# Ten filler products of TensorE left out of a two-layer cross-attention and feed-forward kernel

## The chip, the cores and the metric

The kernel runs on the eight cores of one Trainium2 chip, each with its own rows. The metric is the device time of one execution in microseconds (us), which is that of the slowest core; lower is better.

## The reference

The input x is (2, 2048, 512), the context (2, 154, 256). Four residual steps follow each other, each on the layer norm of x (all in float32):

```python
x = x + L0_xattn(layernorm(x), ctx)   # 16 heads of 32: softmax(Q K^T / sqrt(32)) V, then Wo
x = x + L0_ffn(layernorm(x))          # h = relu(x W_fc^T)^2 (2048 wide), y = h W_proj^T,
                                      # then five steps of a spiking neuron on y: spikes / 5
x = x + L1_xattn(layernorm(x), ctx)   # one head: softmax((x Wq + bq)(ctx Wk + bk)^T)(ctx Wv + bv)
x = x + L1_ffn(layernorm(x))          # (x CB^T) * (SCB / 127) + bias
```

## The kernel before

Each core takes 512 of the 4096 rows, as four row tiles t of 128. Rows are normalised, turned on TensorE (a transpose against the identity) and multiplied by weights that stream in through a ring of seven raw buffers.

To keep precision, a product is done as three: each operand is split into a high part (a cast to fp32r by ScalarE, names ending in _hi) and a low part (the difference, by VectorE for activations and GpSimd for weights, names ending in _lo). `split_matmul` (L172 to L174) issues hi by hi, lo by hi and hi by lo into the same PSUM bank.

Each engine runs a list of steps written out by hand, in order: ORDER_PE for TensorE, ORDER_ACT for ScalarE, ORDER_DVE for VectorE, ORDER_POOL for GpSimd. A step waits for semaphores and then issues its instructions; an engine never passes a step that waits. The steps that matter here:

- `warm(n)`: n products of ones at the very beginning (L885). They are not touched.
- `hidden(f, k)` and `project(f, t)`: the first feed-forward layer, 16 hidden tiles f. hidden accumulates over k in psum_q or psum_o; ScalarE takes the relu (L620), VectorE the square (L789), then both split it. project adds hidden tile f for row tile t into psum_rows; it waits for the low half of the tile (L685) and of its weight (L456).
- `neurons` (VectorE, L804): ten steps per row tile on psum_rows, started by the last projection of that tile.
- `turn_c(t)`, `scores1(t)`, `turn_p(t)`, `values(t)`: the second attention. turn_c turns the normalised rows (L1073), ScalarE and VectorE split them (L630, L821), scores1 multiplies them by the folded keys (14 products of 154 columns into psum_q), VectorE takes the maximum (L829), ScalarE the exponential with its running sum (L639, two records, the second is the read of the sum), turn_p turns the probabilities (L1095, into psum_o), again split by ScalarE and VectorE, values multiplies them by the values, and VectorE adds the result to the rows (`middle`, L843).
- `turn_d(t)`, `linear(t)`: the last layer norm's rows are turned and multiplied by CB; VectorE adds, and the rows are stored tile by tile. The last tile is done in two halves of 256 columns.
- `keep_busy(n)`: n products of a 128x128 matrix of ones with itself, into the bank that turn_d uses later:

```python
def keep_busy(n):

    for _ in range(n):
        nc.tensor.matmul(psum_turn["d"][:, 0:P], ones[:], ones[:], start=True, stop=True)
```

Its product (L1124) has plain float32 operands, and the profile shows two weight loads and two matmul records for each. The step has no wait and no semaphore, and nobody reads what it writes. ORDER_PE holds five such steps: one product behind hidden (7, 1), one behind hidden (9, 1), six behind scores1(0), one between turn_c(3) and values(1), and one between turn_p(3) and turn_d(0).

Of the kernel before, what the change touches and what calls it, by code (L numbers as in the profile page):

```python
# [43 lines left out]
for _f in range(NF):  # L44
# [30 lines left out]
    ("hidden", 3, 3), ("project", 0, 2), ("project", 1, 2), ("hidden", 4, 3), ("hidden", 5, 0), ("project", 0, 3),  # L75
    ("hidden", 5, 1), ("hidden", 5, 2), ("project", 2, 2), ("hidden", 5, 3), ("hidden", 6, 0), ("project", 2, 0),
    ("hidden", 6, 1), ("project", 1, 1), ("hidden", 6, 2), ("hidden", 6, 3), ("project", 2, 1), ("project", 3, 0),
    ("project", 1, 3), ("project", 2, 3), ("project", 4, 0), ("hidden", 7, 0), ("hidden", 7, 1), ("keep_busy", 1),
    ("project", 3, 2), ("hidden", 7, 2), ("project", 3, 1), ("hidden", 7, 3), ("project", 4, 2), ("hidden", 8, 0),
    ("project", 5, 2), ("hidden", 8, 1), ("project", 3, 3), ("project", 5, 0), ("hidden", 8, 2), ("project", 4, 1),  # L80
    ("project", 6, 2), ("project", 4, 3), ("hidden", 8, 3), ("hidden", 9, 0), ("project", 5, 1), ("hidden", 9, 1),
    ("keep_busy", 1), ("project", 6, 0), ("hidden", 9, 2), ("project", 5, 3), ("hidden", 9, 3), ("hidden", 10, 0),
    ("project", 6, 1), ("project", 7, 0), ("project", 6, 3), ("project", 7, 1), ("hidden", 10, 1), ("hidden", 11, 0),
    ("hidden", 11, 1), ("hidden", 10, 2), ("hidden", 10, 3), ("project", 7, 2), ("project", 7, 3), ("hidden", 11, 2),
    ("project", 8, 0), ("hidden", 11, 3), ("hidden", 12, 0), ("hidden", 12, 1), ("hidden", 12, 2), ("hidden", 12, 3),
# [5 lines left out]
    ("project", 15, 1), ("project", 10, 2), ("project", 11, 2), ("project", 8, 3), ("project", 12, 2),  # L91
    ("project", 13, 2), ("project", 14, 2), ("project", 15, 2), ("project", 9, 3), ("turn_c", 0), ("project", 10, 3),
    ("project", 11, 3), ("project", 12, 3), ("project", 13, 3), ("project", 14, 3), ("project", 15, 3), ("turn_c", 1),
    ("scores1", 0), ("keep_busy", 6), ("turn_p", 0), ("scores1", 1), ("turn_c", 2), ("values", 0), ("turn_p", 1),
    ("scores1", 2), ("turn_c", 3), ("keep_busy", 1), ("values", 1), ("turn_p", 2), ("scores1", 3), ("values", 2),
    ("turn_p", 3), ("keep_busy", 1), ("turn_d", 0), ("values", 3), ("turn_d", 1), ("linear", 0), ("turn_d", 2),
    ("linear", 1), ("turn_d", 3), ("linear", 2), ("linear", 3), ("linear", 3, 1)]
ORDER_ACT = [("table",), ("rows_hi", "a", 0), ("rows_hi", "a", 1), ("w_hi", 0), ("keys_hi", 0, 0), ("keys_hi", 0, 1),
    ("rows_hi", "a", 2), ("w_hi", 1), ("first_q_hi", 0), ("rows_hi", "a", 3), ("keys_hi", 1, 0), ("w_hi", 2),
# [1065 lines left out]
```

## Time and profile before

| | us |
|---|---|
| median of three runs | 205.96 |
| lowest and highest run | 204.29, 206.08 |
| profiled execution, its own time | 206.31 |
| its span on the slowest core (core 5) | 204.6 |
| spans of all cores | 201.7 to 204.6 |
| TensorE matmul busy, core 5 | 197.0 |
| VectorE, GpSimd, ScalarE busy, core 5 | 123.6, 110.7, 92.3 |

The span reaches from a core's first to its last instruction. Times in the views count from its start. Matmuls are pipelined, so their rows overlap and their ends are modelled; the chain gives each the part by which it moved the end. A weight load (PEld) runs ahead of its product and is where a wait of TensorE shows first.

### The profile page before, as it was taken

What the parts mean: (1) busy time and instruction counts of PE and PEld (TensorE: products, weight loads), DVE (VectorE), ACT (ScalarE), POOL (GpSimd) and SP (SyncE); (2) the same over time, 40 slices, a digit from 0 to 9 for tenths busy, and PEclk for the clock granted to TensorE, in tenths of its full rate; (3) what the DMA queues carried; (4) which work ended last, traced back from release to release, by engine and by line L of the source; (5) the groups of instructions that cost most, each with busy time, mean ns of one, the idle gap of its engine ahead of it and who ended that gap; (6) DMA issues with size and microseconds to landing.
All of it is one profiled execution on the core that took longest, in us unless ns stands there. A gap on an engine that the chain in (4) does not pass through costs nothing.

```text
span 204.6 us, 3988 instructions; the slowest of 8 cores (201.7 to 204.6 us)
## 1 busy us (share of the span) xinstructions
PE 197.0 (96%) x1080; PEld 157.4 (77%) x1080; DVE 123.6 (60%) x244; ACT 92.3 (45%) x260; POOL 110.7 (54%) x133
## 2 busy tenths in 40 slices
PE   7779999999999999999999999999999999999994
PEld 7679757759647769988788888887887888887884
DVE  2765558579643398650679035424266999988652
ACT  2246889999724213563754334545215011442210
POOL 2453898587660233739947454749910085446620
PEclk9969999999999999999999999999999999999999
DMA  7899523084030010234835326271000000000005
GB/s 144 228 325 200 166 66 90 3 258 205 3 68 35 13 43 0 63 94 121 220 79 151 103 77 173 54 262 53 0 0 6 0 0 0 0 5 0 0 12 197
DMA packets 11173, 17.98 MB, mean 88 GB/s; under 512 B 1296, under 2 KB 4240, under 8 KB 11024
## 3 DMA queue, kind: packets, MB, share of 16 engines
q1 hardware_dynamic: 11152, 17.73, 31.1%
q8 instruction: 10, 0.16, 0.3%
q14 instruction: 11, 0.09, 0.1%
HBM read 16.68 MB, written 1.05 MB: 87 GB/s over the span
## 4 chain that ended last, share of the span: by engine, by line
PE 92%; DMA 4%; SPq 1%; DVE 1%; issue 0%; DVEq 0%
PE psum_rows L172 12%; PE psum_rows L174 11%; PE psum_rows L173 11%; PE psum_q L172 7%; PE psum_q L174 6%; PE psum_q L173 6%; PE psum_tr L972 5%; PE psum_rows L960 5%; PE psum_o L172 4%; DMA wk_sb<-wk 4%; PE psum_o L173 4%; PE psum_o L174 4%; PE psum_o L985 2%; PE psum_o L982 2%; PE psum_q L1020 2%; PE psum_tr L1073 2%
## 5 line engine op out<-in xcount | busy, mean ns | idle before, releaser
L456 POOL TENSOR_TENSOR pr_lo<-raw,pr_hi 128x512 fp32r<-128x512 f32 x16 | 21.7, 1365 | 19.0 <-ACT pr_hi L548 19.0
L456 POOL TENSOR_TENSOR fc_lo<-raw,fc_hi 128x512 fp32r<-128x512 f32 x16 | 22.1, 1389 | 12.9 <-ACT fc_hi L548 12.9
L603 ACT ACTIVATE exps<-psum_rows,minus_max 128x154 f32<-128x154 f32 x64 | 24.2, 404 | 3.4 <-DVE minus_max L729 3.0
L172 PE MATMUL psum_rows<-pr_hi,h_hi 128*128 128x512 f32 x64 | 25.4, 397 | 0.0
L173 PE MATMUL psum_rows<-pr_lo,h_hi 128*128 128x512 f32 x64 | 25.0, 390 | 0.0
L174 PE MATMUL psum_rows<-pr_hi,h_lo 128*128 128x512 f32 x64 | 25.0, 390 | 0.0
L685 DVE TENSOR_TENSOR h_lo<-hidden_rows,h_hi 128x512 fp32r<-128x512 f32 x16 | 17.9, 1128 | 9.1 <-ACT h_hi L626 9.1
L462 POOL TENSOR_SCALAR var_eps<-mean_var 128x1 f32<-128x1 f32 x16 | 4.1, 256 | 32.0 <-DVE mean_var L664 31.9
L498 POOL TENSOR_TENSOR probs<-exps,inv_sum 128x512 f32<-128x512 f32 x16 | 16.7, 1042 | 7.8 <-DVE inv_sum L716 7.5
L789 DVE SCALAR_TENSOR_TENSOR hidden_rows<-psum_q,hidden_rows 128x512 f32<-128x512 f32 x8 | 5.5, 690 | 18.9 <-ACT hidden_rows L620 18.9
L630 ACT CAST xt_hi<-psum_tr 128x512 fp32r<-128x512 f32 x8 | 4.7, 587 | 26.2 <-PE psum_tr L1073 26.2
L804 DVE SCALAR_TENSOR_TENSOR x_rows<-psum_rows,x_rows 128x256 f32<-128x256 f32 x40 | 14.0, 414 | 1.1 <-PE psum_rows L174 1.1
L172 PEld LDWEIGHTS psum_rows<-pr_hi,h_hi 128*128 128x128 f32 x64 | 12.0, 188 | 2.9 <-issue 0.3
L174 PEld LDWEIGHTS psum_rows<-pr_hi,h_lo 128*128 128x128 f32 x64 | 12.0, 188 | 2.6
L603 ACT ACTIVATION_READ_ACCUMULATOR exps<-psum_rows,minus_max 128x1 f32 x64 | 14.0, 219 | 0.0
L173 PEld LDWEIGHTS psum_rows<-pr_lo,h_hi 128*128 128x128 f32 x64 | 12.0, 188 | 2.6
L729 DVE TENSOR_REDUCE minus_max<-psum_rows 128x4 f32<-128x616 f32 x16 | 12.4, 793 | 2.7 <-PE psum_rows L960 2.5
L548 ACT CAST pr_hi<-raw 128x512 fp32r<-128x512 f32 x16 | 9.7, 620 | 9.2 <-PE psum_rows L174 9.2
L620 ACT ACTIVATE hidden_rows<-psum_q 128x512 f32<-128x512 f32 x8 | 4.8, 599 | 19.3 <-PE psum_q L174 19.3
L172 PE MATMUL psum_q<-xt_hi,fc_hi 128*128 128x512 f32 (+1 forms) x36 | 13.5, 375 | 0.0
L172 PE MATMUL psum_o<-xt_hi,fc_hi 128*128 128x512 f32 (+1 forms) x36 | 13.4, 373 | 0.0
L174 PE MATMUL psum_q<-xt_hi,fc_lo 128*128 128x512 f32 (+1 forms) x36 | 13.3, 371 | 0.0
(185 smaller groups left out, 529.9 us busy)
## 6 DMA issues: line engine op xcount, KB each, us to landing
raw<-weights SPq DMA_DIRECT2D x44, 256.0 KB, 3.0
x_rows<-x SPq DMA_DIRECT2D x4, 256.0 KB, 4.2
wv_sb<-wv SPq DMA_DIRECT2D x2, 512.0 KB, 7.6
wq_sb<-wq SPq DMA_DIRECT2D x1, 1024.0 KB, 8.6
out<-x_rows SPq DMA_DIRECT2D x3, 256.0 KB, 2.9
wk_sb<-wk SPq DMA_DIRECT2D x1, 512.0 KB, 5.7
wk_sb<-wk SPq DMA_DIRECT2D x1, 384.0 KB, 7.8
bv_rows<-bv SPq DMA_DIRECT2D x1, 256.0 KB, 7.6
```

The costliest lines, as they stand in the source:

```text
L172: nc.tensor.matmul(out, stat[0], mov[0], start=start, stop=False)
L173: nc.tensor.matmul(out, stat[0], mov[1], start=False, stop=False)
L174: return nc.tensor.matmul(out, stat[1], mov[0], start=False, stop=stop)
L456: nc.gpsimd.tensor_tensor(lo, raw[:, j % RAW_RING], hi.bitcast(F32), ALU.subtract).then_inc(w_lo_done, 1)
L498: nc.gpsimd.tensor_tensor(first, tile[:, :, 0:P], scale.to_broadcast([P, GH, P]), ALU.mult)
L548: nc.scalar.copy(weight(j)[0], raw[:, j % RAW_RING]).then_inc(w_hi_done, 1)
L603: ins = nc.scalar.activation(exps[:, s % 2, h * CTX:(h + 1) * CTX], score_slot(s)[:, h // 2, (h % 2) * CTX:(h % 2 + 1) * CTX], ACT.Exp, bi ...
L685: nc.vector.tensor_tensor(to, source, hi.bitcast(F32), ALU.subtract).then_inc(done, 1)
L729: nc.vector.tensor_reduce(minus_max[:, s], score_slot(s).rearrange("p a (h c) -> p a h c", h=2), AX_X, ALU.max, negate=True).then_inc(max_ ...
L804: nc.vector.scalar_tensor_tensor(out=x_rows[:, t, cols], in0=psum_rows[:, t, cols], scalar=thresholds[n], in1=x_rows[:, t, cols], op0=ALU. ...
L960: mm = nc.tensor.matmul(score_slot(s)[:, two], q[half, g % 2, rows], k[half, g].rearrange("p a n -> p (a n)"), start=(step == 0), stop=(st ...
L972: mm = nc.tensor.transpose(bank(("p", g, b))[0:SIZE[b], t * P:(t + 1) * P], probs[:, g % 2, t, tile_of_keys(b)], ident[:])
```

## The change

The five keep_busy steps, ten products in all, are taken out of ORDER_PE. All other steps stay, in the same order.

```diff
-    ("project", 1, 3), ("project", 2, 3), ("project", 4, 0), ("hidden", 7, 0), ("hidden", 7, 1), ("keep_busy", 1),
+    ("project", 1, 3), ("project", 2, 3), ("project", 4, 0), ("hidden", 7, 0), ("hidden", 7, 1), 
     ("project", 3, 2), ("hidden", 7, 2), ("project", 3, 1), ("hidden", 7, 3), ("project", 4, 2), ("hidden", 8, 0),
...
-    ("keep_busy", 1), ("project", 6, 0), ("hidden", 9, 2), ("project", 5, 3), ("hidden", 9, 3), ("hidden", 10, 0),
+    ("project", 6, 0), ("hidden", 9, 2), ("project", 5, 3), ("hidden", 9, 3), ("hidden", 10, 0),
...
-    ("scores1", 0), ("keep_busy", 6), ("turn_p", 0), ("scores1", 1), ("turn_c", 2), ("values", 0), ("turn_p", 1),
-    ("scores1", 2), ("turn_c", 3), ("keep_busy", 1), ("values", 1), ("turn_p", 2), ("scores1", 3), ("values", 2),
-    ("turn_p", 3), ("keep_busy", 1), ("turn_d", 0), ("values", 3), ("turn_d", 1), ("linear", 0), ("turn_d", 2),
+    ("scores1", 0), ("turn_p", 0), ("scores1", 1), ("turn_c", 2), ("values", 0), ("turn_p", 1),
+    ("scores1", 2), ("turn_c", 3), ("values", 1), ("turn_p", 2), ("scores1", 3), ("values", 2),
+    ("turn_p", 3), ("turn_d", 0), ("values", 3), ("turn_d", 1), ("linear", 0), ("turn_d", 2),
```

## Rows read from the trace of the kernel before

**Rows 1.** The page, part 1: busy us, share of span, instructions.
```profile
PE 197.0 (96%) x1080; PEld 157.4 (77%) x1080; DVE 123.6 (60%) x244; ACT 92.3 (45%) x260; POOL 110.7 (54%) x133
```

**Rows 2.** The chain in order of time: start, us, engine and line.
```profile
112.49 0.22 PE psum_tr L1124 x2
...
125.17 0.22 PE psum_tr L1124 x2
...
173.63 1.38 PE psum_tr L1124 x12
175.01 0.39 PE psum_o L1095 x2
...
181.54 0.22 PE psum_tr L1124 x2
...
186.57 0.68 DVE x_rows L843
187.30 0.43 DVE pt_lo L821
```

**Rows 3.** Timeline of TensorE around 112 us: start, us, instruction, count.
```profile
112.09 0.40 PE L174 MATMUL psum_q<-xt_hi,fc_lo 128*128 128x512 f32 x1
112.33 0.38 PE L1124 MATMUL psum_tr<-ones 128*128 128x128 f32 x2
...
112.78 0.39 PE L173 MATMUL psum_rows<-pr_lo,h_hi 128*128 128x512 f32 x1
```

**Rows 4.** Stretch of 110 to 157: us, TensorE busy, granted clock, DMA.
```profile
110.00:157.00 47.00, 47.00 (x206) 1.00 0.30 86
```

**Rows 5.** Timeline of ScalarE, 171 to 190: the reads of softmax sums.
```profile
174.53 0.19 ACT L639 ACTIVATION_READ_ACCUMULATOR probs<-psum_q,minus_max 128x1 f32 x1
...
178.31 0.20 ACT L639 ACTIVATION_READ_ACCUMULATOR probs<-psum_q,minus_max 128x1 f32 x1
```

**Rows 6.** Timeline of TensorE's weight loads; in brackets the idle time before one.
```profile
122.68 0.19 PEld L172 LDWEIGHTS psum_q<-xt_hi,fc_hi 128*128 128x128 f32 x1
...
174.95 0.21 PEld L1095 LDWEIGHTS psum_o<-ident,probs 128*77 128x77 f32 x2
...
178.73 0.21 PEld L1095 LDWEIGHTS psum_o<-ident,probs 128*77 128x77 f32 x2 [0.32 <-issue]
...
183.23 0.19 PEld L172 LDWEIGHTS psum_q<-m_hi,xt_hi 128*128 128x128 f32 x1
```

**Rows 7.** Timeline of VectorE, 154 to 184: the first two with idle time.
```profile
157.74 3.41 DVE L804 SCALAR_TENSOR_TENSOR x_rows<-psum_rows,x_rows 128x256 f32<-128x256 f32 x10 [1.13 <-PE psum_rows L174]
...
179.31 0.75 DVE L843 SCALAR_TENSOR_TENSOR x_rows<-psum_rows,inv_sum,x_rows 128x512 f32<-128x512 f32 x1 [0.39 <-issue]
...
182.32 0.69 DVE L821 TENSOR_TENSOR xt_lo<-psum_tr,xt_hi 128x512 fp32r<-128x512 f32 x1 [0.50 <-ACT xt_hi L630]
```

**Rows 8.** Timelines of ScalarE and GpSimd, 119 to 123.
```profile
119.02 0.62 ACT L548 CAST pr_hi<-raw 128x512 fp32r<-128x512 f32 x1 [1.76 <-PE psum_rows L174]
...
121.03 1.29 POOL L456 TENSOR_TENSOR fc_lo<-raw,fc_hi 128x512 fp32r<-128x512 f32 x1
```

**Rows 9.** Stretches of the opening, core 1: TensorE busy, granted clock, DMA.
```profile
8.00:10.00 2.00, 1.48 (x12) 1.00 0.95 260
10.00:12.00 2.00, 0.41 (x3) 1.00 0.95 289
```

**Rows 10.** The same stretches of core 5, and the next.
```profile
8.00:10.00 2.00, 1.47 (x12) 1.00 0.92 266
10.00:12.00 2.00, 0.41 (x3) 0.99 1.05 315
12.00:14.00 2.00, 2.00 (x11) 0.50 1.05 320
```

**Rows 11.** Cores: span and mean granted clock of TensorE.
```profile
core 1: 203.0 us, clock 1.000
...
core 5: 204.6 us, clock 0.992
```

## The prediction, made before the change was run

> **What bounds the kernel now.** I read the page first. TensorE's matmul row is busy for 197.0 of 204.6 us, and no other engine passes 124 us [rows 1]. That share proves little by itself, since the ten products that go are themselves part of it: a busy engine may be busy with filler. So I read the chain that ended last next, in order of time, and looked only for the line of the ones (L1124) in it [rows 2]. Its entries are what stood on the path in this execution by the profiler's account; each product of ones is two records, so "x12" is the six of the second softmax stage. Four of the five places appear: 0.22 us at 112.49, 0.22 at 125.17, 1.38 at 173.63 and 0.22 at 181.54. The fifth, before the first transpose of the last layer norm, is absent: at 186.57 the chain runs through VectorE (the residual L843, then the low half of the turned probabilities L821).
>
> The chain, however, goes back through the engine's own previous instruction when nothing else was later by the record. It cannot say what would be late next once that instruction is gone. For this I took the timelines: at each place, when the thing for which the instruction behind the ones waits was finished, and how long a weight load behind a true wait takes to start. One clean case gives that delay. ScalarE's read of the softmax sum for row tile 1 runs 178.31 to 178.51 [rows 5], TensorE's load for the transpose of these probabilities starts at 178.73 after a marked idle time [rows 6]: 0.22 us from the end of the releaser to the load.
>
> **The change part by part.** It takes out ten products (20 weight loads, 20 matmul records). They wait for nothing but a constant, signal nobody, and write a bank that the next transposes overwrite; no other engine, no DMA and no queue sees them go except through TensorE's own times. Nothing is added.
>
> The two between the products of the hidden layer. TensorE steps there at 0.23 us per 512-column product. The last hidden product starts at 112.09, the ones at 112.33, the second product of the next step at 112.78 [rows 3]: 0.69 us for what takes two steps, 0.46, without the ones. So one product of ones costs 0.23 here, as the chain has it within rounding (0.22 [rows 2]); the second place repeats the pattern. TensorE is busy for all 47.00 us from 110 to 157 [rows 4], so both count, 0.44 us together, provided that nothing else holds the later products in place. The tightest weight is that of hidden tile 9: its low half on GpSimd runs 121.03 to 122.32 [rows 8], the load that needs it starts at 122.68 [rows 6]: 0.36 us behind, only 0.14 more than the bare delay. Were that weight fixed in time, the first place would give 0.14 and not 0.22. But GpSimd's turn comes behind ScalarE's conversion at 119.02, and that one waited 1.76 us for a projection of TensorE to free its buffer [rows 8]. It moves with TensorE. I take the full 0.44; the bounds are 0 and 0.46.
>
> From there the saving has to reach the tail. VectorE's spiking-neuron chain starts at 157.74, after 1.13 us of waiting for TensorE, and shows no idle time again until 179.31 [rows 7]. Its start is released by TensorE, so it begins 0.44 us earlier and carries the whole tail along.
>
> The six behind the first scores. They stand from 173.63 to 175.01 in the chain [rows 2]. What follows them is the transpose of the probabilities of row tile 0, and these are ready when ScalarE's accumulator read ends: 174.53 plus 0.19, 174.72 [rows 5]. With the delay of 0.22 the load could start at 174.94; it starts at 174.95 [rows 6]. The six products fill a wait for VectorE's maximum and ScalarE's exponential almost to the nanosecond. Taken out, they leave about 1.38 us of idle TensorE and gain 0.01, which I count as 0. If that cover were gone they would be worth their 1.38.
>
> The one at 181.54. Without it the product of values for tile 1 runs 0.22 us earlier. Behind that stand the scores of row tile 3, whose load starts at 183.23 [rows 6]; they need VectorE's low half of the turned rows, 182.32 to 183.01 [rows 7], plus 0.22: 183.23 again. The transpose that feeds VectorE there stands ahead of the ones in TensorE's order and isn't moved by them. 0 (at most 0.22).
>
> The one before the last transposes. Here the chain runs through VectorE from 186.57 on, and the values of tile 3 behind the ones wait for VectorE until 187.73 [rows 2]; the idle time only grows. 0 (at most 0.22).
>
> Sum: 0.22 + 0.22 + 0 + 0 + 0 = 0.44 us. The profiled execution took 206.31 us (its span of 204.6 and 1.7 around it), so it would take 205.87. The median of the runs shown lies 0.35 lower; on that footing I predict 205.96 - 0.44 = **205.5 us**.
>
> **The clock.** The ones have a second effect that the sum leaves out: they keep TensorE active. The trace holds one fall of the granted clock. On core 5 TensorE had been busy for 1.47 us of the stretch 8 to 10 and for 0.41 of 10 to 12; from 12 to 14 its clock is 0.50, the lower level of 1.2 GHz instead of 2.4 [rows 10]. Core 1 had the same, 1.48 and 0.41, and stayed at 1.00 [rows 9]. The same activity went ahead of a fall on one core and of none on another. Behind the change the quietest place of the tail holds the 1.38 us that the six ones leave, with products back to back on either side [rows 2]; in the opening the empty parts of these two stretches come to 2.12 us. That is why the forecast keeps the clock at full speed, and why a fall stays among the rivals with a good chance. The Trainium skill, "TensorE: Matmul & The Clock Gate", Part 1, speaks against the change: "the default state is throttled, and activity releases the throttle". The fall on core 5 agrees with that; what a gap of 1.38 us does no row here shows. Part 4 of the same page adds that transposes don't count as busy in the same way; the work directly behind the gap is a transpose of 0.39 us [rows 2], so by that rule the quiet place would be longer by that and the last of the rivals below likelier than I hold it; no row here shows it.
>
> **Rivals.**
> - All ten on the path: 0.22 x 4 + 1.38 = 2.26 us, 203.7 us. The chain of the profile speaks for it in four places, the delay of 0.22 us against it [rows 2, 5, 6].
> - The two early ones are covered as well, by weights that don't move with TensorE: 206.0 us. The 0.36 us at hidden tile 9 speaks for it, the released conversion at 119.02 against it [rows 6, 8].
> - Slower: the clock falls in the gap behind the first scores. The price is the difference of the two cores that were alike until the fall, 204.6 less 203.0, 1.6 us [rows 11]. It decides only where the slowest core falls: a core at 203.0 that loses 1.6 merely draws level with core 5, which already paid in the opening. If core 5 itself falls again, 205.96 - 0.44 + 1.6 = 207.1 us; with a second fall in the next quiet place, where VectorE holds the values of tile 3 until 187.73 [rows 2], 208.7. This is the mechanism of the rule quoted above.
> - The change doing nothing at all can be left out: the products are plain entries of TensorE's order.
>
> **How the numbers follow.** A change of this kernel is told from none at about 1%, 2.1 us: faster is below 203.9, slower above 208.0. Forecast 0.62; all ten 0.08; early ones covered 0.08; clock 0.20, of which 0.06 with more than one fall; 0.02 left for what I don't see. The runs before reach from 204.29 to 206.08, so even the forecast with a quick run gives 204.29 - 0.44 = 203.85. The range goes from the rival with all ten, 203.7, to one fall on the slowest core, 207.1. Faster by over 1%: 0.07, nearly all from the first rival. Slower by over 1%: 0.06. The same: 0.87.
>
> **What the changed profile would show.** The steps at 112 and 125 close up to 0.23 us. TensorE gets a new idle time of some 1.3 us ahead of the transpose L1095 of tile 0, released by ScalarE, and one of about 0.7 ahead of the values of tile 3, released by VectorE. VectorE's first neuron starts 0.44 us earlier in relation to the end of the opening, and the distance from it to the last output product stays as it is. The granted clock stays 1.00 from 20 us on. The forecast is wrong if that distance shrinks by over 0.3 us (ones on the path), if the start doesn't move (weights hold it), or if the clock rows show 0.50 anywhere behind 170 us.

## The result: slower by 4.8%, and the profile after

The changed kernel takes 215.34 us (median of four runs, 215.25 to 215.57) against 205.74 (median of four, 204.29 to 206.08). The ratio is 1.048, with a 95% interval of 1.042 to 1.054. The forecast was 205.5, its range ended at 207.1. The comparison that makes these ratios leaves out executions in which one die is longer than the other at a lower clock; here the clock itself is the matter, so the granted clocks of all executions are used below, save one of the kernel before (231.25 us, four cores of one die at 0.82 to 0.89), and a kernel that has no ratio is told by its times.

The cores come first, because the kernel is as long as its slowest one (span, mean granted clock):

```profile
core 0: 212.7 us, clock 0.936
core 1: 202.0 us, clock 1.000
core 2: 211.8 us, clock 0.944
core 3: 211.5 us, clock 0.944
core 4: 213.6 us, clock 0.936
core 5: 213.7 us, clock 0.936
core 6: 212.9 us, clock 0.936
core 7: 201.3 us, clock 1.000
```

Two cores, 1 and 7, are quicker than before; core 1 had 203.0 [rows 11]. The other six are about ten microseconds longer at a lower mean clock. Over the four runs it is 24 of 32 cores. So the change did two things, and the two kinds of core show them apart.

The page of the slowest core, part 1 and the clock of part 2 (40 slices of 5.3 us, tenths of full speed):

```profile
PE 205.7 (96%) x1060; PEld 164.8 (77%) x1060; DVE 123.8 (58%) x244; ACT 92.1 (43%) x260; POOL 110.6 (52%) x133
PEclk9999999999999999999999999999999975555799
```

TensorE has twenty records fewer than in [rows 1] and is 8.7 us longer busy: the same products took longer. Stretches of core 5 (us, TensorE busy, clock, DMA):

```profile
170.00:172.00 2.00, 1.42 (x13) 1.00 0.00 0
172.00:174.00 2.00, 1.24 (x8) 0.84 0.00 0
174.00:176.00 2.00, 2.00 (x11) 0.50 0.00 0
...
194.00:198.00 4.00, 4.00 (x12) 0.50 0.00 0
198.00:202.00 4.00, 4.00 (x16) 0.67 0.00 0
202.00:206.00 4.00, 4.00 (x22) 1.00 0.00 0
```

and of core 1 in the same execution:

```profile
170.00:172.00 2.00, 1.18 (x11) 1.00 0.00 0
172.00:174.00 2.00, 1.47 (x13) 1.00 0.00 0
174.00:176.00 2.00, 2.00 (x15) 1.00 0.00 0
```

Both cores were empty for about 1.35 us of the four from 170 to 174. On core 5 the clock goes to its lower level, 1.2 GHz, and stays there for some 27 us; on core 1 it doesn't. This is the lower-clock stretch of [rows 10], but behind another gap and eight times as long.

What it costs is seen in the steps of TensorE on core 5, here at full clock and at half clock (start, us):

```profile
170.02 0.28 PE L172 MATMUL psum_q<-m_hi,xt_hi 128*128 128x154 f32 x1
170.13 0.28 PE L173 MATMUL psum_q<-m_lo,xt_hi 128*128 128x154 f32 x1
...
172.76 0.41 PE L1095 MATMUL psum_o<-ident,probs 128*77 128x128 f32 x2 [1.34 <-ACT probs L639]
...
173.58 0.42 PE L173 MATMUL psum_q<-m_lo,xt_hi 128*128 128x154 f32 x1
173.79 0.42 PE L174 MATMUL psum_q<-m_hi,xt_lo 128*128 128x154 f32 x1
...
177.42 0.63 PE L174 MATMUL psum_rows<-v_hi,pt_lo 77*128 77x512 f32 x1
177.85 0.63 PE L172 MATMUL psum_rows<-v_hi,pt_hi 77*128 77x512 f32 x1
...
200.14 0.63 PE L173 MATMUL psum_rows<-cb_lo,xt_hi 128*128 128x512 f32 x1
200.56 0.44 PE L174 MATMUL psum_rows<-cb_hi,xt_lo 128*128 128x512 f32 x1
200.84 0.39 PE L172 MATMUL psum_rows<-cb_hi,xt_hi 128*128 128x512 f32 x1
201.07 0.39 PE L173 MATMUL psum_rows<-cb_lo,xt_hi 128*128 128x512 f32 x1
```

The scores step at 0.11 us per product before the fall and at 0.21 behind it; the 512-column products at 0.43 instead of 0.23. The clock comes back at 200.6, in the ninth product of `linear`. Between lie some 39 products of scores (0.10 lost on each, 3.9 us), 24 of the values (0.20, 4.8) and eight of linear (1.6); what is left, some 1 us of the fall's price below, is put down to the transposes and the waits behind them and isn't split up.

The way on VectorE gives the whole of it. On core 5 and then on core 1 of the changed kernel, the first neuron step and the last output step:

```profile
155.53 3.40 DVE L804 SCALAR_TENSOR_TENSOR x_rows<-psum_rows,x_rows 128x256 f32<-128x256 f32 x10 [1.14 <-PE psum_rows L174]
...
211.08 0.42 DVE L850 SCALAR_TENSOR_TENSOR x_rows<-x_rows,psum_q 128x256 f32<-128x256 f32 x1 [0.98 <-PE psum_q L174]
```

```profile
155.28 3.41 DVE L804 SCALAR_TENSOR_TENSOR x_rows<-psum_rows,x_rows 128x256 f32<-128x256 f32 x10 [1.13 <-PE psum_rows L174]
...
199.50 0.42 DVE L850 SCALAR_TENSOR_TENSOR x_rows<-x_rows,psum_q 128x256 f32<-128x256 f32 x1 [0.98 <-PE psum_q L174]
```

That is 55.55 us where the clock fell and 44.22 where it held; before it is 44.36 to 44.41 on all eight cores. Against core 1's 44.22 the fall costs 11.3 us on the three cores at half clock for some 27 us (0, 5 and 6), and 9.7 to 9.8 on the three at half clock for some 24 (2, 3 and 4; tails of 53.90 to 53.99). Core 4 had fallen for 3.4 us in the opening as well.

### The profile page after: what moved, and what is told of

Its sections match the earlier page's. It is cut to its first block, busy times and chain, and to the rows that moved or that the text cites. A ratio compares the mean times of both kernels' runs of the same rounds, so it can differ in the third digit from the quotient of the medians.

```text
span 213.7 us, 3948 instructions; the slowest of 8 cores (201.3 to 213.7 us)
## 1 busy us (share of the span) xinstructions
PE 205.7 (96%) x1060; PEld 164.8 (77%) x1060; DVE 123.8 (58%) x244; ACT 92.1 (43%) x260; POOL 110.6 (52%) x133
## 4 chain that ended last, share of the span: by engine, by line
PE 85%; DVE 4%; issue 4%; DMA 3%; SPq 1%; ACT 0%; DVEq 0%; ACTq 0%
PE psum_rows L172 10%; PE psum_rows L173 10%; PE psum_rows L174 10%; PE psum_q L172 6%; PE psum_q L174 6%; PE psum_q L173 6%; PE psum_tr L972 5%; PE psum_rows L960 4%; PE psum_o L172 4%; PE psum_o L173 4%; PE psum_o L174 3%; DMA wk_sb<-wk 3%; DVE x_rows L804 3%; PE psum_o L985 2%; PE psum_o L982 2%
## 5 line engine op out<-in xcount | busy, mean ns | idle before, releaser
L173 PE MATMUL psum_o<-xt_lo,fc_hi 128*128 128x512 f32 (+1 forms) x36 | 13.3, 370 | 0.0
L173 PE MATMUL psum_q<-xt_lo,fc_hi 128*128 128x512 f32 (+1 forms) x36 | 13.3, 370 | 0.0
```

Source lines behind the costliest of these rows:

```text
L173: nc.tensor.matmul(out, stat[0], mov[1], start=False, stop=False)
```

## The experiments

The first four share one set of runs of before (median 205.95), the last four another (205.77). "Tail" is the way from the first neuron step to the last output step on one core, "feed-forward" that from the first square to the first neuron step; both come from VectorE's timeline. The steps are named as in the order lists; only ORDER_PE is changed unless said otherwise. The edits show only the steps that change, not the whole lines.

**Only the six kept.**

```diff
 # the changed kernel, with
-    ("scores1", 0), ("turn_p", 0),
+    ("scores1", 0), ("keep_busy", 6), ("turn_p", 0),
```

> Only the six ones behind the first scores are kept, the four single ones are gone. Theory (the gap behind the first scores alone lets the clock fall, the singles are only time): granted clock 1.00 on all cores behind 170 us, the way from the first square to the first neuron step shorter by 0.44 us as in the changed kernel (71.67 to 71.23), the tail behind it shorter by 0.1 to 0.3, so some 0.6 us or 0.3% faster than before, about 205.1 against 205.7. Rival (the whole tail has become too quiet, the singles at 181 and 186 count too): the clock falls on some cores at 185 to 190, and the time is 207 us or more.

Measured: 205.04 us (median of twelve), ratio to before 0.9955 (0.9920 to 0.9989). No core shows a mean clock below 0.992 in any of the runs. The one at 0.992 in the profiled run fell in the opening, as in [rows 10]; six others at 0.992 are in runs without a profile. In that opening core 4 fell behind a wait of 1.49 us for a DMA, and core 6 held its clock behind one of 1.95 (core 4, then core 6):

```profile
11.03 0.82 PE L894 MATMUL psum_rows<-ctx_sb,wk_sb 128*128 128x154 f32 x4 [1.49 <-DMA wk_sb<-wk]
...
11.94 0.76 PE L894 MATMUL psum_rows<-ctx_sb,wk_sb 128*128 128x154 f32 x4 [1.95 <-DMA wk_sb<-wk]
```

Core 0 of this kernel, VectorE's first square, first neuron step and last output step:

```profile
83.57 0.69 DVE L789 SCALAR_TENSOR_TENSOR hidden_rows<-psum_o,hidden_rows 128x512 f32<-128x512 f32 x1 [1.59 <-ACT hidden_rows L620]
...
154.78 3.41 DVE L804 SCALAR_TENSOR_TENSOR x_rows<-psum_rows,x_rows 128x256 f32<-128x256 f32 x10 [1.13 <-PE psum_rows L174]
...
199.15 0.42 DVE L850 SCALAR_TENSOR_TENSOR x_rows<-x_rows,psum_q 128x256 f32<-128x256 f32 x1 [0.97 <-PE psum_q L174]
```

The feed-forward way is 71.21 to 71.24 on all cores (before: 71.66 to 71.69), so the two early singles are worth 0.44 us. The tail is 44.34 to 44.40: the two late singles are worth nothing by themselves, and the 0.1 to 0.3 us expected of them didn't come. The tail without the singles isn't too quiet; the rival falls.

**Only the six out.**

```diff
 # the kernel before, with
-    ("scores1", 0), ("keep_busy", 6), ("turn_p", 0),
+    ("scores1", 0), ("turn_p", 0),
```

> Only the six are left out, the four singles stay. Theory (the gap of the six alone): the clock goes to 0.50 at 172 to 176 us on most cores as in the changed kernel, and the time is that of the changed kernel plus the 0.44 us of the two early singles, 215.5 to 216. Rival (all ten together are needed for it): the clock holds, 205.7.

Measured: 215.43 us, the median of six runs from 213.55 to 216.35, with cores at a low clock in each, 32 of 48 in all. The six alone make the fall. Something unforeseen is in it. Cores 0 and 2 of the profiled run:

```profile
core 0: 206.8 us, clock 0.975
...
core 2: 212.0 us, clock 0.943
```

Both fell at about 174, but core 0 came back early (its stretches):

```profile
172.00:174.00 2.00, 0.95 (x9) 0.99 0.00 0
174.00:176.00 2.00, 2.00 (x12) 0.50 0.03 8
...
182.00:184.00 2.00, 2.00 (x11) 0.50 0.00 0
184.00:186.00 2.00, 2.00 (x13) 0.95 0.00 0
```

It was at the lower level for some 10 us, not 24, and its tail of 48.54 is 4.3 us longer than on the four cores that held the clock (44.20 to 44.24); that of core 2, 54.19, is 10.0 longer. Three of the four cores that fell came back there, behind a single one between turn_c (3) and values (1); in the changed kernel, which lacks it, none did. Over all six runs 17 of the 32 have a mean clock of 0.967 to 0.975, near core 0's, and none of the 24 of the changed kernel is above 0.944. That the single product is what brought them back is likely by this, but wasn't tried alone.

**Three of the six.**

```diff
-    ("scores1", 0), ("keep_busy", 6), ("turn_p", 0),
+    ("scores1", 0), ("keep_busy", 3), ("turn_p", 0),
```

> Three of the six, singles kept: a gap of some 0.7 us behind three products instead of 1.38 us. Theory (it is the quietness of that place, by degrees): with half the gap left fewer cores fall or none, between 205.7 us with no core and 215.5 with some cores; the six would then hold more than is needed. Rival (any idle time there lets it fall): most cores at 0.50 from 172 to 176 us, 215.5.

Measured: 204.96 us (ten runs), ratio 0.997 (0.993 to 1.001). No core fell in the tail of the profiled run, and none has a mean clock below 0.992 in any run; where four cores at 0.992 in the other runs fell isn't known. The tail is 44.18 to 44.22, some 0.18 shorter than before.

**Transposes in place of the six.**

```diff
-    ("scores1", 0), ("keep_busy", 6), ("turn_p", 0),
+    ("scores1", 0), ("keep_turning", 12), ("turn_p", 0),
...
+        def keep_turning(n):
+            for _ in range(n):
+                nc.tensor.transpose(psum_turn["d"][:, 0:P], ones[:], ident[:])
```

> The six products of ones are replaced by twelve transposes of a matrix of ones (one record each, some 0.11 us, 1.3 us in all), singles kept. The rule that transposes do not count as activity: the clock falls to 0.50 at 172 to 176 us on most cores, 215.5 to 216 us. Rival (any busy TensorE holds the clock): 1.00 throughout, 205.7 us.

Measured: 205.05 us (ten runs), ratio 0.9955 (0.9919 to 0.9992). The gap is filled by twelve transposes,

```profile
172.73 1.49 PE L1129 MATMUL psum_tr<-ident,ones 128*128 128x128 f32 x12
174.24 0.41 PE L1095 MATMUL psum_o<-ident,probs 128*77 128x128 f32 x2
```

and the clock stays at 1.00 on all cores behind them. In this place they hold it as the six ones do; how little is enough there, a later run shows.

**A block of ones behind the place of the fall.**

```diff
 # the changed kernel, with
-    ("scores1", 0), ("turn_p", 0), ("scores1", 1), ("turn_c", 2),
+    ("scores1", 0), ("turn_p", 0), ("scores1", 1), ("keep_busy", 16), ("turn_c", 2),
```

> The changed kernel (no ones in the gap) with sixteen ones behind the scores of row tile 1, right behind the place where the clock falls. At full clock they are 16 x 0.23 = 3.7 us of pure filler, at half clock some 6.8. Theory (how long a fall lasts is set by how dense the work behind it is): the cores that fall come back to 1.00 by the end of the block, around 182 us, not at 198 to 200, and the time is 209 to 213, less than the changed kernel although it has 3.7 us more work. Rival (a fall in this place lasts its 24 to 27 us whatever follows): 0.50 up to 198 us, 215.3 + 6.8 = 222.

Measured: 210.87 us (210.42 to 212.41), ratio to before 1.025 (1.020 to 1.030), so 4.5 us less than the changed kernel with sixteen useless products more. Six of eight cores fell in the profiled run, four for 3.4 us and two for 6.8. Core 4 is one of the two:

```profile
172.00:174.00 2.00, 1.57 (x9) 0.72 0.04 8
174.00:176.00 2.00, 2.00 (x10) 0.50 0.00 0
176.00:178.00 2.00, 2.00 (x11) 0.50 0.00 0
178.00:180.00 2.00, 2.00 (x12) 0.57 0.00 0
180.00:182.00 2.00, 2.00 (x18) 1.00 0.00 0
```

The tail is 47.78 and 47.79 on the two cores that held the clock, 49.37 to 49.49 after 3.4 us at half clock and 51.07 to 51.09 after 6.8: a fall of 3.4 us costs 1.6 to 1.7 us here too. So the length of a fall, and with it its price, isn't fixed by the place: it depends on the work that follows.

**The six, and four more ones in the opening.**

```diff
 # the kernel with only the six kept, with
-    ("turn", "a", 1), ("warm", 1), ("keys", 0),
+    ("turn", "a", 1), ("warm", 5), ("keys", 0),
```

> The kernel with only the six kept, and four more ones in the opening ahead of the first keys, where TensorE waits for a DMA and one core fell for 3.4 us in the profile of before. Theory (the same quietness makes the fall in the opening, and with it the spread of runs between 204.2 and 206): no core at 0.50 in the first 20 us, runs of 203.6 to 204.4 without the upper group, 0.7 to 1.0% under before. Rival (the ones end before the DMA lands, or delay the keys where it lands early): the same 205.0 as with the six alone, falls as often.

Measured: 204.31 us (six runs, 203.97 to 204.53), ratio 0.9927 (0.9900 to 0.9955). No core is below 0.998 in any of the 48 core runs; of the sixteen runs of the kernel before beside it (without that of 231.25 us), nine had a core at 0.99 and took 205.7 to 206.3, and the seven without took 204.5 to 205.2.

**Three, and the four in the opening.**

```diff
 # the kernel above, with
-    ("scores1", 0), ("keep_busy", 6), ("turn_p", 0),
+    ("scores1", 0), ("keep_busy", 3), ("turn_p", 0),
```

> As the one before with three ones in the gap instead of six. Theory: three hold the clock as they did with the singles, and the tail is 0.17 us shorter, as it was with three and the singles (44.38 to 44.20 from the first neuron to the last step): 203.4 to 204.2. Rival (without the singles three are too few): 0.50 behind 172 us on some cores, 213 to 216.

Measured: 204.10 us (203.64 to 204.21), ratio 0.9916 (0.9886 to 0.9946). No core is below 0.998 here either (48 core runs), so three in the gap hold the clock. It is the lowest median here, though the interval overlaps that of the six. Its opening on core 4, where the DMA still lands 1.59 us late:

```profile
8.97 1.28 PE L885 MATMUL psum_o<-ones 128*128 128x128 f32 x10
11.84 0.77 PE L894 MATMUL psum_rows<-ctx_sb,wk_sb 128*128 128x154 f32 x4 [1.59 <-DMA wk_sb<-wk]
```

**One of the six.**

```diff
 # the kernel before, with
-    ("scores1", 0), ("keep_busy", 6), ("turn_p", 0),
+    ("scores1", 0), ("keep_busy", 1), ("turn_p", 0),
```

> One of the six, the four singles kept: 1.15 us of the gap stay empty. Theory by degrees: between three (no fall in ten runs) and none (falls in every run); a few cores fall in some runs, median 205 to 215. Rival (any product in the gap is enough): no core falls, 205.0. The other way round (one is as none): most runs 213 to 216.

Measured: 205.00 us (ten runs, 204.06 to 207.75), ratio 0.997 (0.994 to 1.000). The gap is still there,

```profile
172.77 0.42 PE L1124 MATMUL psum_tr<-ones 128*128 128x128 f32 x2
174.28 0.41 PE L1095 MATMUL psum_o<-ident,probs 128*77 128x128 f32 x2 [1.08 <-ACT probs L639]
```

1.08 us of it instead of 1.34, and in the profiled run all cores hold the clock behind 170 us. In the other runs four cores have a mean clock of 0.992 and one, in the run of 207.75, of 0.982; where they fell isn't known, as these runs have no profile. Five of eighty is no more than in the kernel before beside it, where ten of 128 are at 0.99.

## Why the prediction was wrong

The sum was nearly right (0.44 us forecast, some 0.6 on the cores that held the clock), the clock wasn't, and the clock is some twenty times the sum. The prediction's own last sign of being wrong, 0.50 behind 170 us, is what came.

- The two early singles, 0.44 us: right. The feed-forward way went from 71.67 to 71.24 on core 5 and by as much on each other core. The three steps at 112 us close up as they should: a hidden product at 111.72 is followed by the projection at 111.96. The weight of hidden tile 9 moved with TensorE; that rival is out.
- The two late singles at 0: right, shown by the run with only the six kept.
- The six at 0.01: the size was off. Their removal shortens the tail by some 0.17 us where the clock holds (44.22 on core 1 of the changed kernel, 44.18 to 44.22 with three kept). The load of the transpose behind them does start about when it did, 17.20 to 17.22 us behind the first neuron step with six and 17.18 to 17.21 with three; the gain comes later, at the third scores' load, 21.34 to 21.38 us behind that step instead of 21.55 to 21.57. What held it there before wasn't traced. The rival with all ten on the path, 2.26 us, is out too.
- **The step that failed** is "that is why the forecast keeps the clock at full speed". It set 1.38 us empty in the tail against 2.12 us in the opening and took the smaller number for the safer one. In the opening one core of eight fell in that profile; in the tail, where less time was empty, 24 of 32 did. Empty time alone doesn't order the two places. It doesn't order the cores within the opening either: with only the six kept, the core that waited 1.49 us there fell and one that waited 1.95 held. What else differs, the kind of products around the gap or how it lies to what went before, wasn't tried and is left open. The quoted sentence of the Trainium skill ("TensorE: Matmul & The Clock Gate", Part 1), that activity releases the throttle, agrees with the runs in two points: filler in the gap prevents the fall, and a block of ones behind it ends it. But in the changed kernel TensorE's busy row was full for nearly all of the 24 to 27 us, and the clock stayed low.
- The third rival had the right mechanism and two wrong terms. Its price of 1.6 us was that of a fall with dense work behind it, 3.4 us at half clock. In the tail the clock stayed low for 24 to 27 us, and the price was 9.7 to 11.3 us. I took the price of a fall from another place without asking what follows here to bring the clock back; the block of ones shows that this decides. And with ten microseconds it no longer matters which core falls: "a core at 203.0 merely draws level" was only true of the small price.
- Part 4 of the same page of the Trainium skill, that transposes don't count as busy in the same way, would have made the rival likelier. The run with twelve transposes in the gap differs from it: here they held the clock at 1.00. As a single product of ones was nearly or fully enough in that gap, the run doesn't show whether a transpose counts for as much as a product.

## What to carry to other kernels

Filler that costs nothing on the path can still be doing a job, and its price when removed isn't its busy time: look for granted clocks below 1.00 anywhere in the traces, and cost a possible fall by how long the work behind it would need to bring the clock back, times what each product loses there. A gap with a busy share that was survived in one place is no proof for another place. And once it is known that filler holds the clock, it can be halved where it is too much and added where a fall is seen: three products instead of ten, plus four in the opening, made the kernel 0.8% faster than before.

## What the runs showed that was not expected

- How steep it is: no product in the gap, 24 of 32 cores fall, and 32 of 48 with the singles kept; one (with 1.08 us still empty), at most five of 80, a share no larger than in the kernel before; three, none of 80 to a mean clock below 0.992, and none of 48 at all once the opening is filled too.
- A fall at about 174 us ended after 3.4 to 6.8 us with a block of ones behind it, after 10 us on three of four cores with a single one at 183, and after 24 to 27 us where only the scores, the values, transposes and the first products of `linear` followed. On the core at 1.2 GHz TensorE's busy share was 100% in nearly all of these stretches; a full busy row is no sign of full speed.
- The spread of the runs of before that go with the last four experiments, 204.5 to 206.3, was mostly one thing: by the mean clocks a core at half clock for 3.4 us, which the profiled runs show in the opening. (The other set of before reached 208.11, with a core at 0.983.) Four ones ahead of a late DMA took it away, and the runs of each version came to lie within 0.6 us.
